# The last pass's layer norm of a graph layer, finished tile by tile

### What does this kernel compute?

```python
h = relu(layernorm(x))                       # x: 32 batches x 256 rows x 512
edge = ln(attn(h, h, h, adj^T) + h, norm1)   # 8 heads of 64
node = ln(h + attn(h, edge, edge, adj), norm2)
hid  = gelu(node @ w1.T + b1)                # 512 -> 2048
out  = ln(node + hid @ w2.T + b2, norm3)     # 2048 -> 512
return x + out
```

### What was edited?

In the last pass alone, VectorE makes sum, statistics, means and variance of a tile before it goes to the next one, and GpSimd takes a power for each tile. For tiles 1 to 3 VectorE then does (z - mean) * gain in one operation and z * rstd + xr in another. For tile 0 VectorE makes -mean * rstd, ScalarE scales and shifts the rows, and GpSimd multiplies by the gain and adds. Each tile's store waits on a semaphore of its own.

```diff
+        BY_POOL = 1
@@ sync
-                    sp.wait_ge(f_final, r * RT + t + 1)
+                    if last:
+                        sp.wait_ge(l_final[t], 1)
+                    else:
+                        sp.wait_ge(f_final, r * RT + t + 1)
@@ gpsimd
+            def tile_power(t):
+                pool.wait_ge(l_var, t + 1)
+                pool.tensor_tensor(rstd[:, t:t + 1], var[:, t:t + 1], neg_half2[:, t:t + 1], ALU.pow).then_inc(l_rstd, 1)
...
                 if last:
-                    power(r)
-                    finish(r, par)
+                    tile_power(0)
+                    tile_power(1)
+                    for t in range(BY_POOL):
+                        pool.wait_ge(l_norm, t + 1)
+                        pool.tensor_tensor(z[par][:, t, :], z[par][:, t, :], gain3[:, :], ALU.mult).then_inc(l_scaled, 1)
+                    tile_power(2)
+                    tile_power(3)
+                    for t in range(BY_POOL):
+                        pool.wait_ge(l_scaled, t + 1)
+                        pool.tensor_tensor(xr[par][:, t, :], xr[par][:, t, :], z[par][:, t, :], ALU.add)\
+                            .then_inc(l_final[t], 1)
@@ scalar
+                if last:
+                    for t in range(BY_POOL):
+                        act.wait_ge(l_shift, t + 1)
+                        act.activation(z[par][:, t, :], z[par][:, t, :], ACT.Identity, bias=shift[:, t:t + 1],
+                                       scale=rstd[:, t:t + 1]).then_inc(l_norm, 1)
@@ vector
+                def tile_stats(t):
+                    dve.wait_ge(f_sum, r * RT + t + 1)
+                    dve.bn_stats(stats[:, t, :], z[par][:, t, :]).then_inc(l_stats, 1)
+
+                def tile_var(t):
+                    dve.wait_ge(l_stats, t + 1)
+                    dve.bn_aggr(mv[:, t, :], stats[:, t, :]).then_inc(l_mv, 1)
+                    dve.wait_ge(l_mv, t + 1)
+                    dve.tensor_scalar(var[:, t:t + 1], mv[:, t, 1:2], LN_EPS, None, ALU.add).then_inc(l_var, 1)
+
+                def tile_shift(t):
+                    dve.wait_ge(l_rstd, t + 1)
+                    dve.scalar_tensor_tensor(shift[:, t:t + 1], mv[:, t, 0:1], -1.0, rstd[:, t:t + 1], ALU.mult, ALU.mult)\
+                        .then_inc(l_shift, 1)
+
+                def tile_gain(t):
+                    dve.wait_ge(l_mv, t + 1)
+                    dve.scalar_tensor_tensor(z[par][:, t, :], z[par][:, t, :], mv[:, t, 0:1], gain3[:, :],
+                                             ALU.subtract, ALU.mult).then_inc(l_gain, 1)
+
+                def tile_out(t):
+                    dve.wait_ge(l_rstd, t + 1)
+                    dve.scalar_tensor_tensor(xr[par][:, t, :], z[par][:, t, :], rstd[:, t:t + 1], xr[par][:, t, :],
+                                             ALU.mult, ALU.add).then_inc(l_final[t], 1)
+
+                for t in range(RT):
+                    sum_of(r, par, t)
+                    tile_stats(t)
+                    tile_var(t)
+                    if t == BY_POOL:
+                        for u in range(BY_POOL):
+                            tile_shift(u)
+                for t in range(BY_POOL, RT):
+                    tile_gain(t)
+                for t in range(BY_POOL, RT):
+                    dve.wait_ge(l_gain, t - BY_POOL + 1)
+                    tile_out(t)
...
-                sums(r, par)
                 if last:
-                    moments(r, par)
-                    spread(r)
-                    normalise(r, par)
+                    finish(r, par)
+                else:
+                    sums(r, par)
```

### Where does the old version spend its time?

One profiled execution on the slowest core, in us unless ns is written; L12 is line 12 of the kernel. 1 busy time (PEld: TensorE's weight loads), 2 busy tenths in 40 slices (PEclk: granted clock), 3 DMA queues, 4 the chain that ended last, 5 costly groups with the idle time before them and its releaser, 6 DMA issues. The chain is left out here.

```text
span 3347.6 us, 61433 instructions
## 1 busy us (share of the span) xinstructions
PE 3276.9 (98%) x21584; PEld 2919.7 (87%) x21584; DVE 2269.5 (68%) x5749; ACT 1503.6 (45%) x4136; POOL 1493.1 (45%) x1133
## 2 busy tenths in 40 slices
PE   6899999999999999999999899999999999999997
PEld 5799999999999999999999778888888888888886
DVE  5688888888888888888888854444444444444443
ACT  4566666666666666666666631111111111111110
POOL 1255555555565555555554443333333333333334
PEclk8999999999999999999999999999999999999999
DMA  3122322323233323223232252111111111111110
GB/s 117 45 74 74 74 74 74 74 71 83 70 74 78 75 70 76 73 72 77 70 81 72 55 155 62 51 51 50 50 50 50 43 34 43 44 47 43 47 51 26
DMA packets 521789, 217.49 MB, mean 65 GB/s; under 512 B 385472, under 2 KB 465344, under 8 KB 521536
## 3 DMA queue, kind: packets, MB, share of 16 engines
q1 hardware_dynamic: 521536, 214.24, 24.4%
HBM read 148.14 MB, written 66.06 MB: 64 GB/s over the span
## 5 line engine op out<-in xcount | busy, mean ns | idle before, releaser
L796 PE MATMUL proj_ps<-matrices 128*128 128x256 f32 (+1 forms) x2560 | 805.2, 315 | 4.5 <-DVE matrices L1088 3.0
L798 PE MATMUL proj_ps<-matrices 128*128 128x256 f32 (+1 forms) x2560 | 780.5, 305 | 0.0
L797 PE MATMUL proj_ps<-matrices 128*128 128x256 f32 (+1 forms) x2560 | 779.8, 305 | 0.0
L1523 ACT ACTIVATE hid<-hid_ps,b_c 128x512 f32<-128x512 f32 x256 | 176.6, 690 | 1155.5 <-PE hid_ps L1466 1155.5
L1559 DVE CAST hid_hi<-hid 128x512 fp32r<-128x512 f32 x256 | 156.7, 612 | 711.4 <-ACT hid L1523 711.4
L796 PEld LDWEIGHTS proj_ps<-matrices 128*128 128x128 f32 x2560 | 488.5, 191 | 38.3 <-issue 5.8
L798 PEld LDWEIGHTS proj_ps<-matrices 128*128 128x128 f32 x2560 | 488.4, 191 | 22.1
L990 ACT ACTIVATE probs<-quad_ps,neg_max 128x256 f32<-128x256 f32 x1024 | 468.8, 484 | 77.9 <-DVE neg_max L1114 68.8
L797 PEld LDWEIGHTS proj_ps<-matrices 128*128 128x128 f32 x2560 | 489.2, 191 | 16.3
L1114 DVE CUSTOM_DVE_ANT_0 quad_ps<-quad_ps,mask 128x256 f32<-128x256 f32 x1024 | 402.2, 458 | 13.0 <-POOL mask L708 8.7
L1464 PE MATMUL hid_ps<-z_t_hi,matrices 128*128 128x512 f32 x1024 | 399.1, 390 | 5.0 <-PEq L394 4.4
(11 more groups left out here) (114 smaller groups left out, 6702.8 us busy)
## 6 DMA issues: line engine op xcount, KB each, us to landing
pe<-x SPq DMA_DIRECT2D x32, 512.0 KB, 3.7
pe_rows<-pe SPq DMA_DIRECT2D x32, 512.0 KB, 2.8
pe_again<-pe_rows SPq DMA_DIRECT2D x32, 512.0 KB, 3.7
node_rows<-rows SPq DMA_DIRECT2D x64, 256.0 KB, 2.9
z_blocks<-node_rows SPq DMA_DIRECT2D x64, 256.0 KB, 4.3
z<-node_rows SPq DMA_DIRECT2D x16, 1024.0 KB, 6.8
xr<-x SPq DMA_DIRECT2D x16, 1024.0 KB, 8.0
out<-xr SPq DMA_DIRECT2D x64, 256.0 KB, 2.0
```

What stands on the lines that cost most here:

```text
L796: mm(out, stat_hi, mov_hi, start=first, stop=False)
L797: mm(out, stat_hi, mov_lo, start=False, stop=False)
L798: return mm(out, stat_lo, mov_hi, start=False, stop=last)
```

### How fast was the old version?

| | |
|---|---|
| median of 3 runs | 3350.12 us (3349.99 to 3352.5) |
| profiled execution: its time, its span | 3349.4 us, 3347.6 us |
| busy over the span: PE, DVE, ACT, POOL | 98%, 68%, 45%, 45% |
| 3327.3 to 3329.4: PE, DVE, ACT, POOL busy | 2.03, 2.07, 0, 0 us |
| 3329.4 to 3334.1: PE, DVE, ACT, POOL busy | 0, 3.54, 0, 0.98 us |
| 3334.1 to 3340.3: PE, DVE, ACT, POOL busy | 0, 3.81, 0, 5.54 us |
| 3340.3 to 3345.2: PE, DVE, ACT, POOL busy | 0, 0, 0, 4.88 us |
| 3345.2 to 3347.6: all four | 0 us |
| POOL in the pass before the last | busy from 3174.03 to 3202.80 us, then idle until 3252.70 |

### What was predicted before the run?

GpSimd's ten microseconds of multiplies and adds bound the end. With VectorE's chain to 3334.5, 3.9 us of fused operations, 1.2 contention and 2.5 store, the end is 3342.1, saving 5.5: 3350.12 - 5.5 = 3344.6 us, range 3343.0 to 3346.2.

### Did it help?

About level: a run takes 0.17% less time than it did.

The changed kernel took 3344.88 us (median of 18 runs, 3343.2 to 3348.15) against 3350.74 us (18 runs, 3348.85 to 3352.5): ratio 0.9983, 95% interval 0.9977 to 0.9990. The medians differ by 5.86 us, and the interval lies wholly on the faster side. The forecast was 3344.6 us, within 3343.0 to 3346.2.

The account below looks back on a forecast made before the run.

Parts of the forecast that it names:

- The four tiles' sums, statistics and variances on VectorE: Last pass, VectorE: sum 0.68, statistics 0.62, means and variance 0.4 us; with waits about 1.77 us a tile, 7.1 for four.
- the small shift: VectorE's -mean * rstd for tile 0 in the last pass; with it VectorE's statistics chain was to end at 3334.5 us.
- Six fused operations at a two-input operation's price: VectorE's three gain and three output operations in the last pass: 0.69 us each, less in succession, 3.9 us together.
- 1.2 us of contention: Added to VectorE's fused operations because GpSimd's last power and its add fall into that stretch; VectorE ends at 3339.6 us.
- The store after the last operation: End of the last pass: from last row operation to end, 2.5 us against 2.4 before, as stores come closer together.
- The first tile done in time and the powers off the path: GpSimd, last pass: the first tile's add (1.23 us) done before VectorE ends at 3339.6 us; the powers delay nothing.
- The way to a slower kernel: Fused operations 1.66 us each regardless of GpSimd (5 us more), sixteen small steps 0.15 us dearer (2.4 us): 3352 us.
- The final time: Whole kernel: end at 3342.1 us, saving 5.5 us, rest untouched, so 3350.12 - 5.5 = 3344.6 us.

### Why was the prediction right?

**The main cause.** The last pass has no next pass to hide its norm, so whatever finishes its rows last adds to the span in full. Before, that was GpSimd with four multiplies (5.52 us) and four adds (4.91 us) in a row. The change finishes three of the four tiles on VectorE instead, with two fused operations a tile: the gain operation, (z - mean) * gain, and the output operation, z * rstd + xr. They come every 0.66 us where GpSimd does not interfere. Measured from the first sum to the end of the span, the stretch went from 20.27 to 14.58 us, 5.69 us; the medians went from 3350.74 to 3344.88 us. The stretch divides so:

| part | before, us | after, us |
|---|---|---|
| from the first sum until the last tile's variance (after: until the first gain operation) | 5.64 | 7.04 |
| the power and the first subtract-and-scale, before any row can be finished | 1.83 | 0 |
| finishing the rows | 10.39 | 5.06 |
| from the last row operation to the end of the span | 2.41 | 2.48 |

So the row work saves 5.33 us. Another 1.83 us go because the gain operation subtracts the mean without needing the power: the first one starts before GpSimd's last power does. The longer way to the last variance takes 1.40 us back.

**The parts, by experiment.** Each kernel changes one part of the one above it. Each length is from one profiled execution:

| kernel | first sum to end, us | step, us |
|---|---|---|
| before | 20.27 | |
| tile-by-tile order alone, GpSimd multiplying and adding for all tiles | 18.94 | -1.33 |
| the same order, VectorE finishing all four tiles in fused operations that do not wait for the power | 14.89 | -4.05 |
| the change: tile 0 by ScalarE and GpSimd | 14.58 | -0.31 |

Taken the other way round, VectorE finishing all four tiles in the old order, without the tile-by-tile part, is 13.38 us long: 6.89 us less than before, more than the whole change saves. So finishing the rows on VectorE, in fused operations, is what pays. The tile order helps only while GpSimd is the one that ends last (1.33 us); once VectorE ends last it costs 1.51 us (14.89 against 13.38), because sum, statistics, means and variance then wait for each other within a tile: 1.75 us a tile, with the last variance 7.12 us after the first sum, against 5.64 us when each kind of operation runs over all tiles. The stores were not the point either: before, too, each tile was stored as its add ended, and from the last row operation to the end of the span it was 2.4 us before and 2.48 us after.

**The terms of the sum.**
- The four tiles' sums, statistics and variances on VectorE: I had put them at 7.1 us, with the small shift ending 7.17 us after the first sum. The last variance ended after 7.12 us. The total is right, in part by luck. I had a tile at 0.68 us for the sum, 0.62 for the statistics, 0.4 for means and variance and 0.07 for waits. From start to start it took 0.73, 0.73 and 0.29 us: the statistics of one tile by themselves took longer than I had read from four in a row, and the small steps took less.
- Six fused operations at a two-input operation's price, 3.9 us, and 1.2 us of contention, together 5.1 us: measured 3.07 + 2.06 us with 0.07 us of overlap, 5.06 us. Right in sum, and here too two small misses offset: with GpSimd's add left out, the three gain operations fell from 3.07 to 2.07 us and the six took 4.05 us, so the contention was 1.0 us. I had put it on the last power and the add; the power's share is nothing on VectorE's side.
- The store after the last operation, taken at 2.5 us: 2.48 us.
- The first tile done in time and the powers off the path: GpSimd's add ended at 3337.79 us, 2.53 us ahead of VectorE's last operation, and the first gain operation began before the last power.
- The way to a slower kernel, fused operations at 1.66 us with or without GpSimd and small steps 0.15 us dearer: the fused operations took 0.74 us alone, and 1.75 us only beside GpSimd's add; with its small steps a tile took 1.75 us, no more than the 1.77 us forecast.
- The final time: I had subtracted 5.5 us from 3350.12 us, the median of three runs. The medians of 18 runs differ by 5.86 us and start from 3350.74 us, so the two small misses nearly cancel in 3344.6 against 3344.88 us.

**Why the contention looks as it does.** GpSimd's add ran from 3336.39 to 3337.79 us; the third gain operation began at 3336.59 us and ended at 3338.34 us, 0.55 us after the add. Both read two full-width tiles from SBUF. The first two gain operations, begun before the add, took 0.74 us each. The Trainium skill's page "SBUF — State Buffer", section "Who interferes with whom", says that a VectorE instruction with two SBUF inputs contends with a GpSimd instruction that reads SBUF, that the ports they share are an exclusive lock, and that issue order decides who blocks. The trace agrees: the gain operation, begun 0.2 us after the add, was 1.0 us late and ended only after it. The sums, whose one input is in PSUM, took 0.69 us beside the powers and beside GpSimd's multiply, as without them.

**What stays open.** The runs of one kernel spread by up to 5.7 us (3341.87 to 3347.59 with VectorE finishing all tiles in the old order), as much as the change saves, and the first sum began anywhere between 3327.33 and 3329.22 us. What moves the 3300 us ahead of the end is not known. That VectorE finishing all tiles in the old order is also faster than the change by time is not shown, since the intervals of their ratios overlap (0.9969 to 0.9988 and 0.9977 to 0.9990); the shorter end is seen in one timeline. No run has VectorE finish the rows without fusing, so the share of the fusing is not measured. As an estimate, four tiles with a subtract-and-scale at 0.54 us and two plain operations at 0.68 us each (a subtract-and-scale alone, and the pitch of the sums) are 7.6 us, against 5.38 us for the eight fused operations with VectorE finishing all tiles, and the first of them would wait for the power.

### What carries over to other kernels?

Look for the stretch at the end that no next iteration covers, and count there every operation of the engine that ends last: work that is free in the loop on a slow engine has its full price in that stretch, and a faster engine that has gone idle should take it, with steps fused and put in an order that does not wait for a small result of another engine (here the power, 1.83 us with the step behind it). Order by tiles pays when it feeds an engine that lies behind; where one engine does both the statistics and the finishing, tile order only adds dependent steps (here 1.5 us), so run each kind of operation over all tiles. Handing part of the rows to another engine is worth little when that engine's operations block those of the first (here 1.33 us of work taken off VectorE, 5.38 against 4.05 us of fused operations, gave back 0.31 us).

### What did the runs show of the hardware?

- Where GpSimd and VectorE blocked each other, it fell on the operation that came second. A power on one column took 0.56 us beside sums and statistics, and 0.99 us when it began 0.17 us after a gain operation; the gain operations beside it kept their 0.74 us. With four columns it took 1.02 us before and 1.36 us beside the gain operations. With GpSimd finishing all tiles tile by tile, VectorE's subtract-and-scale took 0.54 us when it came first and 1.48 us when it began 0.07 us after a multiply. Not every operation is touched: in that kernel statistics that began 0.24 us after a multiply took their 0.69 us.
- A fused operation of two full-width inputs and a column (128x512) took 0.74 us, one every 0.66 us. The plain two-input operation of that size took 0.69 us (the sums, one every 0.68 us), so the second arithmetic step is all but free.
- Two dependent operations on VectorE, joined by a semaphore, stood 0.03 us apart (3328.95 + 0.70 to 3329.68). The 1.5 us that the tile order costs are more than these gaps, because neighbours of one kind overlap: from start to start a tile took 0.73 us for the sum, 0.73 for the statistics and 0.29 for means and variance in tile order, and 0.66, 0.59 and 0.12 when each kind ran over all four tiles.
- Four stores of 256 KB issued 0.66 us apart, with VectorE finishing all four tiles, still landed 2.1 us after their issue, as those 1.2 us apart did in the kernel before (2.0 us).
